# Copying score rows one row at a time, with block 0's flag loads and the entity load re-ordered, in a two-layer graph kernel

## What was changed

Each of the three rows is now copied by a DMA of its own, in pieces of at most 16 tiles that do not cross the ring's end, each piece with a semaphore of its own; TensorE waits for a piece only ahead of its first tile, and for that piece alone. Five of block 0's repeated loads are issued before the last unit's rows and the other 28 behind them. Three finishing steps of block 6 on VectorE stand later among the 33 flag steps (`evac` after flag 20 where it was 14, `copy_x1T` after 25 where it was 20, `split_yz` after 30 where it was 25), and TensorE's `turn_x1` and `weigh_x1` in the last unit stand at tiles 10 and 14 where they were at 24 and 28. The entities are loaded in two halves, and VectorE's product and sum over them are done in two halves; GpSimd's first loads of `adj_t` follow the second half.

```diff
@@ -22,8 +22,10 @@
 IT = IB // P
 TILES = N // P
 J = 125
+R = P - J
 JT = 66
 JLAST = N - (JT - 1) * J
+EH = JT // 2
 PAIR = 2
 PW = PAIR * IB
 BP = JT // PAIR
@@ -31,7 +33,7 @@
 RING = 24
 SLOTS = 5
 ESLOTS = 5
-SPREAD = 9
+SPREAD = 16
 SPLIT = 112
 WARM = 10
 LEAD = 22
@@ -186,7 +188,7 @@
         turn_d = turn[:, 0:2, :].rearrange("p q (r w) -> p r q w", r=4)[:, :, :, 0]
         agg_ps = [ps[:, 3 * n:3 * n + 3, 0:3 * XU] for n in range(2)]
 
-        ld_ent = sem("ld_ent")
+        ld_ent = [sem(f"ld_ent{k}") for k in range(2)]
         xs_ld = [sem(f"xs_ld{k}") for k in range(2)]
         ld_w = sem("ld_w")
         ld_1 = sem("ld_1")
@@ -219,7 +221,7 @@
         parts_in = sem("parts_in")
         parts_T = sem("parts_T")
         rowst_in = sem("rowst_in")
-        rows_ld = sem("rows_ld")
+        rows_ld = [sem(f"rows_ld{i}") for i in range(4)]
         shift_in = sem("shift_in")
         decay_in = sem("decay_in")
         relu_in = sem("relu_in")
@@ -277,17 +279,18 @@
         def slot(q):
             return (q % RING) * PW
 
-        def slot_runs(u):
-            q0, n = first_pair(u), pairs_of(u)
-            head = min(n, RING - q0 % RING)
-            runs = []
-            for q, m in ((q0, head), (q0 + head, n - head)):
-                for k in range(0, m, SPREAD):
-                    runs.append((slot(q + k), min(SPREAD, m - k) * PAIR))
-            return runs
-
-        def rows_due(u):
-            return 16 * sum(len(slot_runs(v)) for v in range(u + 1))
+        def row_pieces(u):
+            first, n = first_pair(u) * PAIR, pairs_of(u) * PAIR
+            pieces, t = [], 0
+            while t < n:
+                at = (first + t) % (RING * PAIR)
+                m = min(SPREAD, n - t, RING * PAIR - at)
+                pieces.append((t, at * IB, m))
+                t += m
+            return pieces
+
+        def rows_due(u, i):
+            return 16 * R * sum(len(row_pieces(v)) > i for v in range(u + 1))
 
         def last_tile(u):
             return (first_pair(u) + pairs_of(u)) * PAIR
@@ -312,7 +315,9 @@
             sp.dma_start(w_s[:], w_t).then_inc(ld_w, 16)
             sp.dma_start(a_s[:], a_col).then_inc(ld_w, 16)
             load_xs(0)
-            sp.dma_start(ent[:], ent_t.rearrange("p (t f) -> p t f", f=F)).then_inc(ld_ent, 16)
+            for k in range(2):
+                sp.dma_start(ent[:, k * EH:(k + 1) * EH, :], ent_t.rearrange("p (k n) -> k p n", k=2)[k]
+                             .rearrange("p (t f) -> p t f", f=F)).then_inc(ld_ent[k], 16)
             load_xs(1)
             for h in range(2):
                 sp.dma_start(wt_s[h * F:(h + 1) * F, :].rearrange("f (k o) -> f k o", k=2),
@@ -392,7 +397,7 @@
                 pool.wait_ge(var_in, b + 1)
                 pool.tensor_tensor(mom[:, 7, :], mom[:, 6, :], half[:, :], ALU.pow).then_inc(var_out, 1)
 
-            pool.wait_ge(ld_ent, 16)
+            pool.wait_ge(ld_ent[1], 16)
             load_adj(0)
             load_adj(1)
             pool.wait_ge(range_in, 2)
@@ -401,11 +406,11 @@
                 load_adj(q)
 
             def place_rows(u):
-
                 pool.wait_ge(rowst_in, u + 1)
-                for at, n in slot_runs(u):
-                    pool.dma_start(off[J:P, at:at + n * IB].rearrange("k (t i) -> k t i", i=IB),
-                                   rowst[:, :].unsqueeze(1).to_broadcast([3, n, IB])).then_inc(rows_ld, 16)
+                for i, (_, at, n) in enumerate(row_pieces(u)):
+                    for k in range(R):
+                        pool.dma_start(off[J + k:J + k + 1, at:at + n * IB].rearrange("k (t i) -> k t i", i=IB),
+                                     rowst[k:k + 1, :].unsqueeze(1).to_broadcast([1, n, IB])).then_inc(rows_ld[i], 16)
 
             for q in range(TOTAL):
                 e = q - BP
@@ -427,8 +432,9 @@
                 for u in range(U - 1):
                     if q == first_pair(u + 1) - (u == 0):
                         place_rows(u)
-            place_rows(U - 1)
             for r in range(BP):
+                if r == ESLOTS:
+                    place_rows(U - 1)
                 if r < ESLOTS:
                     pool.wait_ge(edge_st[r], stores_of(r))
                 else:
@@ -488,9 +494,12 @@
                 V.tensor_reduce(s_col[:, b * IT:(b + 1) * IT], x_b, AX.X, ALU.add).then_inc(s_in, 1)
 
             item_logits(0)
-            dve.wait_ge(ld_ent, 16)
-            link(V.tensor_tensor(tmp, ent[0:J], wa[0:J, 1, :].unsqueeze(1).to_broadcast([J, JT, F]), ALU.mult), prep)
-            link(V.tensor_reduce(t_lo[0:J], tmp, AX.X, ALU.add), prep)
+            for k in range(2):
+                dve.wait_ge(ld_ent[k], 16)
+                part = slice(k * EH, (k + 1) * EH)
+                link(V.tensor_tensor(tmp[:, part], ent[0:J, part], wa[0:J, 1, :].unsqueeze(1)
+                                     .to_broadcast([J, EH, F]), ALU.mult), prep)
+                link(V.tensor_reduce(t_lo[0:J, part], tmp[:, part], AX.X, ALU.add), prep)
             V.tensor_reduce(small[0:J, 0:1], t_lo[0:J], AX.X, ALU.max).then_inc(range_in, 1)
             link(V.tensor_reduce(small[0:J, 8:9], t_lo[0:J], AX.X, ALU.min), prep)
             V.tensor_scalar(small[0:J, 1:2], small[0:J, 8:9], -1.0, None, ALU.mult).then_inc(range_in, 1)
@@ -716,21 +725,24 @@
 
             V.memset(x16_all[:, JT - 1, :], 0.0).then_inc(x2_clear, 1)
             last = BLOCKS - 1
-            for r in range(BP):
+            def flags_again(r):
+
                 v, k = divmod(r, GROUP)
                 dve.wait_ge(score_in, (TOTAL - RING + r // 2 + 1) * PAIR)
                 dve.wait_ge(again_ld[r % ESLOTS], r // ESLOTS * 16 + 16)
                 V.tensor_scalar(edge2[v][0:J, k * PW:(k + 1) * PW], edge[0:J, r % ESLOTS, :], 1.0, None,
                                 ALU.is_equal, saturate=False).then_inc(e2_made, 1)
+            for r in range(BP):
+                flags_again(r)
                 if r == 8:
                     add_elu(last - 1)
                 if r == 12:
                     take_x1(last - 1)
-                if r == 14:
+                if r == 20:
                     evac(U - 2)
-                if r == 20:
+                if r == 25:
                     copy_x1T(last - 1)
-                if r == 25:
+                if r == 30:
                     split_yz(last - 1)
 
             dve.wait_ge(prob_in, BLOCKS * JT)
@@ -814,7 +826,8 @@
 
                 act.wait_ge(parts_T, u + 1)
                 if u:
-                    act.wait_ge(rows_ld, rows_due(u - 1))
+                    for i in range(len(row_pieces(u - 1))):
+                        act.wait_ge(rows_ld[i], rows_due(u - 1, i))
                 A.copy(rowst[:, :], turn_r).then_inc(rowst_in, 1)
 
             def take_items(b):
@@ -905,7 +918,8 @@
                           stop=True, skip_group_check=True)
             pe.wait_ge(wa_in, 1)
             turn_items(0)
-            pe.wait_ge(ld_ent, 16)
+            for k in range(2):
+                pe.wait_ge(ld_ent[k], 16)
             EIGHT = HALF // F
             whole_eights = (JT - 1) // EIGHT
             for n in range(whole_eights):
@@ -968,6 +982,10 @@
             def add(g):
 
                 q = g // PAIR
+                u = [v for v in range(U) if first_pair(v) <= q][-1]
+                for i, (t, _, _) in enumerate(row_pieces(u)):
+                    if t == g - first_pair(u) * PAIR:
+                        pe.wait_ge(rows_ld[i], rows_due(u, i))
                 if by_vector(g):
                     pe.wait_ge(vrelu_in, vector_relus(g))
                 else:
@@ -995,7 +1013,6 @@
                 M(ps[:, 5, :], ones[0:J, :], ent[0:J, 0:EIGHT, :].rearrange("p t f -> p (t f)"), start=True, stop=True)
             turn_best(0)
             turn_parts(0)
-            pe.wait_ge(rows_ld, rows_due(0))
             add(0)
             G = BLOCKS * JT
             for u in range(U):
@@ -1016,16 +1033,13 @@
                     if u + 1 < U and t == (n - TURN_PARTS[0] if early else TURN_PARTS[1]):
                         turn_parts(u + 1)
                     if closes(u) and UNITS[u][0] >= 1:
-                        if t == 24:
+                        if t == (24 if u + 1 < U else 10):
+                            pe.wait_ge(evac_step, 2 * u)
+                            turn_x1(UNITS[u][0] - 1)
+                        if t == (28 if u + 1 < U else 14):
                             if u + 1 < U:
                                 pe.wait_ge(rowst_in, u + 2)
-                            else:
-                                pe.wait_ge(evac_step, 2 * (U - 1))
-                            turn_x1(UNITS[u][0] - 1)
-                        if t == 28:
                             weigh_x1(UNITS[u][0] - 1)
-                    if t + 1 == n and u + 1 < U:
-                        pe.wait_ge(rows_ld, rows_due(u + 1))
                     if g + 1 < G:
                         add(g + 1)
                     if t == 1 and u:
```

## What the kernel has to compute

```python
# layer 0: attention over 8192 entities, masked by adj (8192 x 8192 int32), F = 64
Wh = item_embs @ W
We = entity_embs @ W
scores = (Wh @ a1)[:, None] + (We @ a2)[None, :]
e = jnp.where(scores > 0, scores, 0.2 * scores)
e = jnp.where(adj > 0, e, NEG_BIG)
attention = softmax(e, axis=1)
x = layernorm(x + elu(attention @ entity_embs + x))
# layer 1: mean over the neighbours by the same adj, then a small product
a = (adj == 1)
x1 = a @ x / sum(a, axis=1)
x = layernorm(x + concatenate([x1, x], axis=1) @ weight + bias)
```

## The kernel as it stood

| what | value |
|---|---|
| median of 3 runs | 1547.48 us |
| profiled execution | 1548.35 us, span 1546.5 us, mean granted TensorE clock 0.963 |
| busy share of the span | TensorE 87%, ScalarE 74%, VectorE 66%, GpSimd 23% |
| ScalarE exp, line 802 | 528 of 1100 ns |
| ScalarE relu, line 793 | 503 of 1118 ns |
| GpSimd row copies, line 407 | 41 issues, 30.2 us, mean 742 ns |
| GpSimd repeated loads of block 0, line 436 | 33 issues, mean 634 ns, 10.7 us to landing |
| VectorE entity product, line 492, and sum, line 493 | 4.56 us, 4.55 us |

### Profiler output for the unedited kernel

One profiled execution on the slowest core, in us unless ns is written; L12 is line 12 of the kernel. 1 busy time (PEld: TensorE's weight loads), 2 busy tenths in 40 slices (PEclk: granted clock), 3 DMA queues, 4 the chain that ended last, 5 costly groups with the idle time before them and its releaser, 6 DMA issues.

```text
span 1546.5 us, 42204 instructions
## 1 busy us (share of the span) xinstructions
PE 1342.8 (87%) x18313; PEld 722.0 (47%) x18576; DVE 1025.1 (66%) x1662; ACT 1146.9 (74%) x1112; POOL 361.7 (23%) x593
## 2 busy tenths in 40 slices
PE   6589769888989898988989898998898979998996
PEld 3233323334333333433334333333433339998996
DVE  7856887866886788678777867787682653332222
ACT  0688879989999999999999999999999960000000
POOL 1211432232232224232323322232211210000000
PEclk9799999999999999999999999999999999999998
DMA  7968999999999999999999999999986999997970
GB/s 195 184 127 154 210 184 212 163 208 162 213 157 224 178 210 165 219 179 191 192 192 193 168 220 175 213 158 222 180 174 104 201 198 280 312 318 253 305 251 22
DMA packets 135331, 304.14 MB, mean 197 GB/s; under 512 B 31953, under 2 KB 32017, under 8 KB 135017
## 3 DMA queue, kind: packets, MB, share of 16 engines
q0 software_dynamic: 79824, 219.58, 76.8%
q1 hardware_dynamic: 53017, 77.62, 15.7%
q10 hardware_dynamic: 2304, 4.20, 0.7%
HBM read 386.88 MB, written 66.91 MB: 293 GB/s over the span
## 4 chain that ended last, share of the span: by engine, by line
issue 31%; ACT 28%; PE 27%; DVE 6%; DMA 5%; POOL 1%; SPq 0%; POOLq 0%; ACTq 0%; DVEq 0%
ACT prob L802 19%; PE ps L989 18%; ACT ps L793 7%; PE ps L977 6%; DMA off<-rowst 3%; DVE best L536 2%; PE ps L1043 2%; DMA adjb<-adj_t 1%; DVE off L521 1%; ACT rowst L818 1%; DMA edge<-adj_t 1%; PE ps L964 1%; DVE ps L543 1%; DMA ent<-ent_t 1%; DVE top L578 0%
## 5 line engine op out<-in xcount | busy, mean ns | idle before, releaser
L802 ACT ACTIVATE prob<-ps,t_lo 125x1024 f32<-125x1024 f32 x528 | 580.6, 1100 | 58.3 <-PE ps L977 57.8
L989 PE MATMUL ps<-prob,ent 125*32 125x256 f32 x8448 | 577.1, 391 | 15.4 <-ACT denT L811 15.4
L793 ACT ACTIVATE ps<-s_bc,t_hi 125x1024 f32<-125x1024 f32 x503 | 562.1, 1118 | 15.9
L989 PEld LDWEIGHTS ps<-prob,ent 125*32 125x32 f32 x8448 | 223.1, 110 | 341.6 <-issue 195.3
L977 PE MATMUL ps<-off,negrow 128*128 128x512 bf16 x793 | 265.4, 390 | 125.9 <-ACT ps L793 38.7
L521 DVE TENSOR_SCALAR off<-adjb,code 125x1024 bf16<-125x1024 bf16 x528 | 234.6, 486 | 172.1 <-DMA adjb<-adj_t 108.7
L989 PE MATMUL ps<-prob,ones 125*32 125x256 f32 x4224 | 330.6, 385 | 0.0
L536 DVE TENSOR_TENSOR best<-best,off 125x2048 bf16<-125x2048 bf16 x264 | 321.7, 1219 | 1.1
L418 POOL DMA_DIRECT2D edges<-edge x214 | 122.3, 571 | 600.6 <-DVE edge L531 600.4
L1043 PE MATMUL ps<-adjb,off 125*128 125x129 f16 x4224 | 246.9, 222 | 16.8 <-DVE ps L737 8.6
L1043 PEld LDWEIGHTS ps<-adjb,off 125*128 125x128 fp8e4 x4224 | 246.2, 99 | 17.4 <-DVE ps L737 8.8
(11 more groups left out here) (122 smaller groups left out, 471.6 us busy)
## 6 DMA issues: line engine op xcount, KB each, us to landing
adjb<-adj_t POOLq DMA_DIRECT2D x264, 512.0 KB, 16.0
edges<-edge POOLq DMA_DIRECT2D x231, 256.0 KB, 14.2
off<-edges SPq DMA_DIRECT2D x77, 768.0 KB, 5.2
edge<-adj_t POOLq DMA_DIRECT2D x33, 512.0 KB, 10.7
s_bc<-s_row SPq DMA_DIRECT2D x8, 512.0 KB, 8.0
ent<-ent_t SPq DMA_DIRECT2D x1, 2112.0 KB, 8.3
x_d<-x SPq DMA_DIRECT2D x8, 260.0 KB, 19.5
xs<-x_t SPq DMA_DIRECT2D x8, 256.0 KB, 12.2
```

The costliest lines, as they stand in the source:

```text
L793: A.activation(score[g % 2][0:J], s_bc[0:J, b % 2, :], ACT.Relu, bias=t_hi[0:J, jt:jt + 1]).then_inc(relu_in, 1)
L802: A.activation(prob[0:J, g % PROBS, :], score[g % 2][0:J], ACT.Exp, bias=t_lo[0:J, jt:jt + 1]).then_inc(prob_in, 1)
L989: ins = M(ps[r * COL:(r + 1) * COL, 4 + k // 2, k % 2 * QUART:(k % 2 + 1) * QUART], side, pr[:, r * QUART:(r + 1) * QUART], start=fresh an ...
```

## Measured

About level: a run takes 0.47% less time than it did.

| kernel | runs | median us | lowest to highest |
|---|---|---|---|
| before | 20 | 1544.33 | 1539.02 to 1548.13 |
| after | 20 | 1537.11 | 1531.22 to 1541.87 |

The ratio after to before is 0.9953, with a 95% interval of 0.9941 to 0.9965, so the kernel is 7.2 us faster. A second set of runs on one chip, with the whole change beside its parts, gave 1538.52 us against 1543.89 us, ratio 0.9963, interval 0.9946 to 0.9981.

A forecast was written before the change was run, and what follows sets the result against it. ScalarE was taken to set layer 0's pace at 2.2 us a tile, TensorE layer 1's. Terms 4 + 7 - 6 = 5 us gained gave 1542 us, between 1530 and 1555.

The forecast's parts named there:

- the start: Layer 0's start: entity product and sum, 9.1 us in series, run by halves while the second half loads; 4 us gained.
- the row copies: Block 0 and start of block 1: TensorE's five row waits, 34.0 us, shrink by waiting per piece; 7 us gained.
- the end of layer 0: Last unit: 14 us stall of the main chain behind flags 20 and 25, 8.58 us flag wait gone; about 6 us lost.
- the way to a much slower kernel: Row waits hardly shrink and the stalled TensorE returns at half clock, for 1556 us; chance of slower 0.23.

## Looking back

### Why the time came out as forecast, though one step was missing and two were mis-sized

The forecast was 1542 us from 1547.48, 5 us gained: 4 at the start, 7 from the row copies, 6 lost at the end of layer 0. The medians moved by 7.2 us (1544.33 to 1537.11) and by 5.4 us in a second set. The sum was right in size, its terms were not: two of them were too large together by some 8 us and the largest gain was missing, and that these made up for each other is luck.

**The main cause was not in the forecast.** The diff also moves a wait: in six units TensorE no longer waits for ScalarE to read the next unit's rows out of PSUM before it transposes `x1`, only before the products four tiles later. Before, TensorE stood 1.85 us at each of six such places (11.1 us in the trace) and ScalarE, which sets the pace, lost 1.0 us there, or 2.2 to 2.4 us where the granted clock then fell from 2.4 to 1.2 GHz. With this wait alone moved, the kernel was 3.9 us faster (ratio 0.9977, interval 0.9961 to 0.9993). With it alone put back, the changed kernel took 1545.70 us against 1538.52, and nothing of the gain was left (ratio to the kernel before 1.0010). The line stood in the page before, in TensorE's waits (`PE ps L954 <- ACT rowst L818: 11.1, 6, 1.9`), and the edit stood in the diff; the forecast set neither beside the other.

**The start, forecast at 4 us, gave 0.4 us in the trace.** VectorE did finish the entity work 2.3 us earlier, at 17.8 us. But its next step waits for an all-reduce on GpSimd, and that ran at 22.27 us where it had run at 22.30: it comes 9.7 and 9.9 us after GpSimd's preceding load issues (9.5 to 10.4 us in all ten traces), whatever VectorE does. In the profile this is the idle time ahead of the all-reduce that ends with "issue". With those issues moved 2.7 us forward, the all-reduce came at 19.21 us and the first exp 3.2 us earlier than in the changed kernel. The step that failed is that the two VectorE operations were taken for the path to the start since they stood in the chain of waits; the chain had 1.58 us of "issue" behind them, and a second path of nearly the same length ran beside them. The Trainium skill, "GPSIMD Engine Reference", Instruction dispatch, says that the first call of a freshly loaded kernel on GpSimd pays a load of about 6 us that no instruction shows. The traces show such a gap, but of 9.5 to 10.4 us, and for the sum here the measured gap is the one to use.

**The row copies, forecast at 7 us, were worth about 3.** Out of the changed kernel they cost 2.9 us (1541.44 against 1538.52), and alone they gave 1.5 us, which is within noise (ratio 0.9990, interval 0.9975 to 1.0006). The waits themselves shrank by more than forecast, 34.0 us to 17.8 with the copies alone and to 19.1 and 18.1 in the two traces of the whole change, where the forecast had 7 us off. The step that failed is that all of what TensorE waits less was counted as time gained. What was missed is what stands next to them. With the copies alone, TensorE came earlier and then waited 10.0 us for VectorE's minima and 7.7 us for the relu of tile 69, the first one that VectorE does, and VectorE had just waited 7.4 us for adjacency to land. In this stretch the supply of adjacency, by way of VectorE, is nearly as late as the rows. A row wait of 16 us less left ScalarE 1.1 us less idle. The Trainium skill, "DMA: Bandwidth & Descriptors", Why a DMA increments its semaphore by 16 and not by 1, says that a copy spreads over the largest number of DMA engines, up to 16, that divides its outermost dimension of more than one element on both sides. By that, an estimate that leaves out the exception the page makes for some direct copies, three rows in one DMA use three engines and sixteen tiles of one row sixteen. No run here shows it: no view has the engines of one copy, and while the median time to landing over all copies fell from 6.1 to 4.4 us, the copies also became smaller, and the commonest before (three rows of 18 tiles, 108 KB) took 3.7 us and the commonest after (one row of 16 tiles, 32 KB) 4.6 us.

**The end, forecast at 6 us lost, was right in size, and its reason half told.** The forecast had TensorE stand about 11 us for the step behind flag 20, the main chain 14 us later, and the wait of 8.58 us for the last flags gone. The trace has 11.7 us, 14.6 us between tiles 506 and 520, and no wait. Of the 14.6 us, 11.5 are the stand, 1.4 the next tile (the granted clock was 0.52 over the 5 us behind the stand), and 1.7 the step behind flag 25. So TensorE did come back at half clock, which the forecast named only as a part of the way to a much slower kernel, and it cost no more than that. Alone, this part made the kernel 4.8 us slower (ratio 1.0037, interval 1.0023 to 1.0050). Putting the steps back was no better (ratio 0.9958): VectorE then stands 20.8 us at the step that waits for TensorE, and the flags come late again. The forecast had the wait ahead of layer 1 go since the flags come 11 us earlier. What it left out is a second path that ended only 0.5 us before the flags' own: the first rows of `x`, loaded back from memory behind block 6's finishing steps, landed at 1275.03 us where PSUM was clear at 1275.56. In the changed kernel both were early enough, the rows at 1239.22 us and the last flag at 1233.3 us, since TensorE's part in those steps was moved up too. With the five loads early and the steps in their old places the wait was 9.4 us. No run moves one of the two paths alone.

**What stays open.** Taken out of the whole, the parts sum to -7.2 (wait) - 2.9 (rows) + 4.8 (end, alone) = -5.3 us, against 5.4 measured for the whole; alone they sum to -3.9 - 1.5 + 4.8 = -0.6. The difference of 4.7 us is within the sum of the uncertainties, some 2 to 3 us each, and no run settles whether the parts help each other. One way in which they could is that a wait may or may not cost the clock, as seen above.

### What to carry to other kernels

Go through a diff wait by wait, not only operation by operation, and set each moved wait beside its line in the list of waits: 1.9 us six times on the engine that feeds the pace-setter outweighed a rewrite of the copies. A wait taken away is worth what is left after the next one in line: look up in the same stretch who else comes just in time, here VectorE and its loads, and count the gain on the pace-setting engine (ScalarE's idle time) and not on the one that waited. Where a step is moved across two engines that wait for each other, forecast both stands; here an early place stalled TensorE for 11.7 us and a late one VectorE for 20.8.

### What the runs showed of the hardware

The same stand of 1.85 us was followed in some executions by a stretch at 1.2 GHz and in others not: 1.00 or 0.76 of granted clock over the 7 us around it, and 1.0 or 2.4 us of cost. It fell in 13 of 24 places (six of six in the trace of before, none of six with the row copies alone, three of six with the end alone, four of six with the wait put back). In the timed runs the mean granted clock goes with the time: of the changed kernel the execution of 1531.22 us had 0.973 and that of 1541.87 us 0.967. Much of the spread of 10 us between executions goes with it; which causes which was not tried.

The first all-reduce on GpSimd came 9.5 to 10.4 us after the issues ahead of it in all ten traces, with its operands ready 1.0 to 4.4 us before it.
